# Graph-attention kernel on one core: x is also passed transposed, and the split of h and u reads SBUF instead of TensorE's output

**Profile.** The page is one execution under the profiler, slowest core; times in us unless marked ns, Lnnn a source line. Parts: engine busy times, 40 slices in busy tenths (PEclk is TensorE's granted clock), DMA queues, the critical chain, the costliest instruction groups (busy, mean ns, idle before and its releaser), DMA issues.

```text
span 264.6 us, 5563 instructions
## 1 busy us (share of the span) xinstructions
PE 253.7 (96%) x1542; PEld 206.8 (78%) x1542; DVE 230.5 (87%) x607; ACT 214.0 (81%) x389; POOL 212.0 (80%) x282
## 2 busy tenths in 40 slices
PE   7978999999999999999999999999999999999991
PEld 6957787878878877887878778788878888788790
DVE  0989879996999989899899979899899978898665
ACT  4599979897898969888897978989699879878623
POOL 1356997978499998999888989999979999996553
PEclk9999999999999999999999999999999999999997
DMA  6999744264376852667547752947628558010104
GB/s 196 331 374 354 255 162 145 92 208 147 124 233 206 267 167 65 220 218 221 159 134 230 228 172 108 277 159 222 214 48 249 167 185 266 4 41 2 40 0 123
DMA packets 34438, 46.41 MB, mean 175 GB/s; under 512 B 1648, under 2 KB 26224, under 8 KB 34416
## 3 DMA queue, kind: packets, MB, share of 16 engines
q1 hardware_dynamic: 34272, 46.14, 54.7%
q10 hardware_dynamic: 144, 0.00, 0.0%
HBM read 41.95 MB, written 4.19 MB: 174 GB/s over the span
## 4 chain that ended last, share of the span: by engine, by line
PE 91%; DVE 4%; ACT 2%; DMA 1%; issue 1%; POOL 0%; DVEq 0%; SPq 0%
PE turned L590 20%; PE S L566 18%; PE mix L617 15%; PE S L574 9%; PE mix L625 6%; PE mix L623 6%; PE mix L624 6%; PE aux L656 2%; PE aux L527 2%; PE S L617 1%; DMA x_turn<-in_x_dram 1%; DVE masked L891 1%; DVE leaky L866 1%; PE mix L514 1%; DVE probsT_lo L952 1%
## 5 line engine op out<-in xcount | busy, mean ns | idle before, releaser
L385 POOL TENSOR_SCALAR adj_sb<-adj_sb 128x1024 f32<-128x1024 int32 x64 | 78.5, 1226 | 20.0 <-DMA adj_sb<-in_adj_dram 8.7
L590 PE MATMUL turned<-ident,probs 128*128 128x128 f32 x512 | 76.7, 273 | 3.0 <-DVE probsT_lo L952 1.6
L590 PEld LDWEIGHTS turned<-ident,probs 128*128 128x128 f32 x512 | 61.3, 140 | 20.1 <-issue 7.4
L773 ACT ACTIVATE probs<-masked,negmax 128x1024 f32<-128x1024 f32 x64 | 74.4, 1162 | 1.5 <-DVE negmax L891 0.9
L765 ACT COPY leaky<-S 128x896 f32<-128x896 f32 (+7 forms) x63 | 40.4, 641 | 22.3 <-PE S L574 15.0
L952 DVE TENSOR_TENSOR probsT_lo<-turned,probsT_hi 128x512 fp32r<-128x512 f32 x64 | 43.9, 686 | 12.4 <-ACT probsT_hi L783 11.6
L866 DVE SCALAR_TENSOR_TENSOR leaky<-S,leaky 128x896 f32<-128x896 f32 (+7 forms) x63 | 45.7, 726 | 8.8 <-ACT leaky L765 8.8
L891 DVE CUSTOM_DVE_ANT_0 masked<-leaky,adj_sb,oldmin 128x896 f32<-128x896 f32 (+6 forms) x56 | 49.6, 886 | 1.3
L783 ACT CAST probsT_hi<-turned 128x512 fp32r<-128x512 f32 x64 | 38.6, 603 | 10.3 <-PE turned L590 9.9
L617 PE MATMUL mix<-probsT,x_sb 128*128 128x512 f32 x90 | 43.6, 593 | 0.0
L878 DVE CUSTOM_DVE_ANT_0 masked<-S,adj_sb 128x128 f32<-128x128 f32 (+6 forms) x56 | 38.0, 678 | 0.0
(11 more groups left out here) (93 smaller groups left out, 430.6 us busy)
## 6 DMA issues: line engine op xcount, KB each, us to landing
adj_sb<-in_adj_dram SPq DMA_DIRECT2D x31, 1024.0 KB, 5.3
x_sb<-in_x_dram SPq DMA_DIRECT2D x8, 512.0 KB, 6.3
out_dram<-normed SPq DMA_DIRECT2D x15, 256.0 KB, 5.4
x_turn<-in_x_dram SPq DMA_DIRECT2D x7, 512.0 KB, 3.8
adj_sb<-in_adj_dram SPq DMA_DIRECT2D x2, 512.0 KB, 5.6
x_turn<-in_x_dram SPq DMA_DIRECT2D x2, 256.0 KB, 3.3
out_dram<-normed SPq DMA_DIRECT2D x2, 128.0 KB, 2.1
a_sb<-in_L_gnn_a_dram SPq DMA_DIRECT2D x3, 0.5 KB, 5.9
```

Source lines behind the costliest of these rows:

```text
L385: nc.gpsimd.tensor_scalar(mask[:, t % RA], adj_sb[:, t % RA], -1.0, BIG, ALU.add, ALU.mult) \
L590: mm = nc.tensor.transpose(turned[:, half, k * P:(k + 1) * P], probs[:, t % 2, j * P:(j + 1) * P], ident[:])
L773: nc.scalar.activation(probs[:, t % 2], masked[:, t % 2], ACT.Exp, bias=negmax[:, c:c + 1], scale=-1.0, accum_out=rowsum[:, c:c + 1]).then ...
```

**Timings so far.**

| | before |
|---|---|
| median of 3 runs | 267.25 us (266.69 to 267.58) |
| profiled execution, its own time | 266.85 us |
| span of the profiled execution | 264.6 us |
| TensorE matmul (PE) busy | 253.7 us, 96% |
| VectorE (DVE) busy | 230.5 us, 87% |
| ScalarE (ACT) busy | 214.0 us, 81% |
| GpSimd (POOL) busy | 212.0 us, 80% |
| share of the chain that ended last | PE 91%, DVE 4%, ACT 2% |
| DMA | 46.41 MB, mean 175 GB/s |

**Reference program.**

```python
def _edge_scores(h, a_k):
    e = jnp.einsum('bid,bjd->bij', h * a_k[:, 0], h)
    return jax.nn.leaky_relu(e, negative_slope=LEAKY_SLOPE)
...
e_0 = _edge_scores(h, a_0)
...
scores = jnp.where(adj == 1, e_0, NEG_INF)
...
alpha = jax.nn.softmax(scores, axis=-1)
return jnp.einsum('bij,bjd->bid', alpha, h)
...
x = _layernorm(x + _L0_gnn_ref(x, adj, a_0, a_1, a_2, a_3), axis=-1)
```

**Change tried.** kernel() lays out a second copy of x as (8, 128, 1024), and the kernel loads that copy into a double buffer xT_sb in place of x_turn. TensorE's 64 transposes of x are gone, and so are their waits on aux. ScalarE makes h_hi and u_hi, and VectorE h_lo, from xT_sb in SBUF. The whole u, which ScalarE made from aux, is made by GpSimd from xT_sb, right ahead of GpSimd's own subtraction. The splits stand at other steps of the batch element. For the first element the order at the start is changed too: VectorE rounds the left half of h, ScalarE the right one, GpSimd makes the low part of u's right half, and the load of the second element's copy stands behind one more load of adjacency tiles and waits for nothing.

```diff
@@ -47,7 +47,7 @@
 PERIOD = 16
 
 
-def gat_residual_norm(nc, x, adj, a_0, a_1, a_2, a_3, out):
+def gat_residual_norm(nc, x, xT, adj, a_0, a_1, a_2, a_3, out):
     B, N, D = x.shape
     TB = N // P
     T = B * TB
@@ -62,6 +62,9 @@
 
 
     TURN, REST = 2, 11
+    U_HIGH, U_HIGH_FIRST = (0, 3), (2, 4)
+    U_LOW, U_LOW_FIRST = (1, 5), (3, 5)
+    H_SPLIT, H_SPLIT_FIRST = (2, 4), (3, 5)
     MIX, BACK, NORM, STORE = 6, 11, 15, 17
     CHECK = 2
     END = G * (NG - 1) + STORE + 1
@@ -101,7 +104,7 @@
         u_hi = sb("u_hi", [P, 2, N], F32R)
         u_lo = sb("u_lo", [P, 2, N], F32R)
         u_sb = sb("u_sb", [P, HALF])
-        x_turn = sb("x_turn", [P, TB, D])
+        xT_sb = sb("xT_sb", [P, 2, N])
         x_sb = sb("x_sb", [P, 2, TB, D])
         mixT = sb("mixT", [P, HALF])
         y = sb("y", [P, 2, G, D])
...
@@ -243,10 +245,11 @@
             if not isinstance(r, int):
                 eng.sem_inc(turns, 1)
 
-        def x_turned_in(s):
-
-            n, half = s // TB + 1, s % TB // G
-            return [(n, half)] if s % G == 1 and n < B else []
+        def halves_at(s, steady, first):
+
+            n, at = s // TB + 1, s % TB
+            steps_of = first if n == 1 else steady
+            return [(n, steps_of.index(at))] if at in steps_of and 1 <= n < B else []
 
         def leaky_cols(J, c0, c1):
 
...
@@ -290,14 +294,14 @@
             for slot in range(2):
                 sp.sem_inc(stored[slot], 16)
             for half in range(2):
-                sp.dma_start(x_turn[:, half * G:(half + 1) * G], x_b[0][:, half * G:(half + 1) * G]) \
-                    .then_inc(x_first_loaded[half], 16)
+                cols = slice(half * HALF, (half + 1) * HALF)
+                sp.dma_start(xT_sb[:, 0, cols], xT[0][:, cols]).then_inc(xT_first_loaded[half], 16)
             sp.dma_start(adj_sb[:, 0, :], adj_p[0][:, 0]).then_inc(adj_first_loaded, 16)
             sp.dma_start(adj_sb[:, 1, :], adj_p[0][:, 1]).then_inc(adj_loaded[0], 16)
-            sp.wait_ge(xT_ready, 2)
-            sp.dma_start(x_turn[:], x_b[1]).then_inc(x_turn_loaded, 16)
             for q in range(1, RA // 2):
                 sp.dma_start(adj_sb[:, 2 * q:2 * q + 2, :], adj_p[q]).then_inc(adj_loaded[q], 16)
+                if q == 1:
+                    sp.dma_start(xT_sb[:, 1], xT[1]).then_inc(xT_loaded, 16)
                 if q < 3:
                     sp.dma_start(x_sb[:, q - 1], x_b[q - 1]).then_inc(x_loaded[q - 1], 16)
             for k, a in ((1, a_1), (2, a_2), (3, a_3)):
@@ -314,9 +318,13 @@
                 n = s // TB + 2
                 if s % TB == G and n < B:
 
-                    sp.wait_ge(xT_ready, due(r, 2 * BATCHES, 2 * n))
+                    sp.wait_ge(h_lo_ready, due(r, 2 * BATCHES, 2 * (n - 1)))
                     own_turn(sp, r, sp_turn)
-                    sp.dma_start(x_turn[:], x_b[index(r, BATCHES, n)]).then_inc(x_turn_loaded, 16)
+                    sp.wait_ge(u_lo_ready, due(r, 2 * BATCHES, 2 * (n - 2) + 1))
+                    if s == G:
+                        sp.wait_ge(first_u_lo_ready, 2)
+                    own_turn(sp, r, sp_turn)
+                    sp.dma_start(xT_sb[:, n % 2], xT[index(r, BATCHES, n)]).then_inc(xT_loaded, 16)
                 if s % 2 == 0 and s + RA < T:
 
                     sp.wait_ge(masked_ready, due(r, PERIOD, s + 2))
@@ -385,10 +393,24 @@
                 nc.gpsimd.tensor_scalar(mask[:, t % RA], adj_sb[:, t % RA], -1.0, BIG, ALU.add, ALU.mult) \
                     .then_inc(mask_ready, 1)
 
+            def whole_u(r, n, half):
+
+                if n == 0:
+                    pool.wait_ge(a_loaded, 16)
+                    pool.wait_ge(xT_first_loaded[1], 16)
+                else:
+                    pool.wait_ge(u_lo_ready, due(r, 2 * BATCHES, 2 * n + half - 1))
+                    if half == 0:
+                        pool.wait_ge(xT_loaded, due(r, 16 * BATCHES, 16 * n))
+                own_turn(pool, r, pool_turn)
+                nc.gpsimd.tensor_scalar(u_sb[:], xT_sb[:, n % 2, half * HALF:(half + 1) * HALF], a_sb[:, 0:1], 1.0,
+                                        ALU.mult, ALU.mult).then_inc(u_ready, 1)
+
             def split_low_u(r, n, half):
 
                 cols = slice(half * HALF, (half + 1) * HALF)
-                pool.wait_ge(u_ready, due(r, 2 * BATCHES, 2 * n + half - 1))
+                pool.wait_ge(u_ready, due(r, 2 * BATCHES, 2 * n + half))
+                pool.wait_ge(u_hi_ready, due(r, 2 * BATCHES, 2 * n + half + 1))
                 own_turn(pool, r, pool_turn)
                 nc.gpsimd.tensor_tensor(u_lo[:, n % 2, cols], u_sb[:], u_hi[:, n % 2, cols].bitcast(F32),
                                         ALU.subtract).then_inc(u_lo_ready, 1)
@@ -462,15 +484,17 @@
                                                   rstd[:, b, k:k + 1], ALU.add, ALU.mult)
                 ins.then_inc(normed_ready, 1)
 
+            whole_u(0, 0, 1)
             make_mask(0, 0)
+            split_low_u(0, 0, 1)
             make_mask(0, 1)
 
             def step(r, s):
                 if s + 2 < T:
                     make_mask(r, s + 2)
-                for n, half in x_turned_in(s - 1 if s == G + 2 else s - 2):
-                    if s != G + 3:
-                        split_low_u(r, n, half)
+                for n, half in halves_at(s, U_LOW, U_LOW_FIRST):
+                    whole_u(r, n, half)
+                    split_low_u(r, n, half)
                 if s < T and s % TB == 4:
                     split_x(r, s // TB)
                 g, at = divmod(s - MIX, G)
@@ -513,28 +537,15 @@
                 for _ in range(count):
                     nc.tensor.transpose(mix[:, 0:P], ident[:], ident[:])
 
-            def turn_x(r, s, n, half):
-
-                to = turned[:, half] if n == 0 else aux
-                if n == 0:
-                    pe.wait_ge(x_first_loaded[half], 16)
-                elif half == 0:
-                    pe.wait_ge(x_turn_loaded, due(r, 16 * BATCHES, 16 * n))
-                if s >= BACK + 2:
-
-                    pe.wait_ge(y_ready, due(r, PERIOD, s - (BACK + 2) + G))
-                for k in range(G):
-                    mm = nc.tensor.transpose(to[:, k * P:(k + 1) * P], x_turn[:, half * G + k, :], ident[:])
-                mm.then_inc(xT_ready, 1)
-
             def first_scores():
 
                 for half, done in ((0, first_S_ready), (1, S_ready)):
                     cols = slice(half * HALF, (half + 1) * HALF)
                     if half == 0:
+                        pe.wait_ge(u_hi_ready, 1)
+                        pe.wait_ge(first_h_left_ready, 1)
+                    else:
                         pe.wait_ge(h_hi_ready, 1)
-                    else:
-                        pe.wait_ge(first_h_right_ready, 1)
                     nc.tensor.matmul(S[:, 0, cols], u_hi[:, 0, 0:P], h_hi[:, 0, cols], start=True, stop=False)
                     if half == 0:
                         pe.wait_ge(first_u_lo_ready, 1)
@@ -548,12 +559,12 @@
                 if t == 0:
                     return first_scores()
                 elif t == 1:
+                    pe.wait_ge(first_u_lo_ready, 2)
+                elif t == G:
                     pe.wait_ge(u_lo_ready, 1)
-                elif t == G:
-                    pe.wait_ge(u_lo_ready, 2)
                 elif J == 0:
                     pe.wait_ge(h_lo_ready, due(r, 2 * BATCHES, 2 * (t // TB) + 2))
-                    pe.wait_ge(u_lo_ready, due(r, 2 * BATCHES, 2 * (t // TB) + 2))
+                    pe.wait_ge(u_lo_ready, due(r, 2 * BATCHES, 2 * (t // TB) + 1))
                 if t >= 2:
 
                     pe.wait_ge(leaky_ready, due(r, PERIOD, t - 1))
@@ -579,9 +590,6 @@
 
                 if half == 0:
                     pe.wait_ge(probs_ready, due(r, PERIOD, t + 1))
-                if t == 0:
-
-                    pe.wait_ge(u_lo_ready, 2)
                 if t >= 1:
 
                     pe.wait_ge(probsT_lo_ready if half else probsT_ready, due(r, PERIOD, t))
@@ -649,18 +657,12 @@
                 if g >= 1:
 
                     pe.wait_ge(y_ready, due(r, PERIOD, G * g))
-                for n, half in x_turned_in(BACK + G * g - 2):
-
-                    pe.wait_ge(u_ready, due(r, 2 * BATCHES, 2 * n + half - 1))
                 for k in range(G):
                     mm = nc.tensor.transpose(aux[:, k * P:(k + 1) * P], mixT[:, k * P:(k + 1) * P], ident[:])
                 mm.then_inc(back_ready, 1)
 
             pe.wait_ge(consts_ready, 1)
-            keep_busy(9)
-            turn_x(0, 0, 0, 0)
-            turn_x(0, 0, 0, 1)
-            keep_busy(6)
+            keep_busy(15)
 
             def step(r, s):
                 if s < T:
@@ -675,8 +677,6 @@
                 g, q = divmod(s - MIX, G)
                 if 0 <= g < LAST_G:
                     mix_block(r, g, 2 * q)
-                for n, half in x_turned_in(s):
-                    turn_x(r, s, n, half)
```

(76 more changed lines are left out.)

**Predicted.** TensorE was taken to bound the steady part. 2.0 us at the start plus 6.6 us from the transposes, minus 4.1 us lost to GpSimd and VectorE, gave 4.5 us gained: 262.7 us, range 258.5 to 268.0 us.

**After the run.** New time over old: 1.036, so slower.

The changed kernel takes 277.0 us (median of 4 runs, 276.5 to 277.5) against 267.4 us for the kernel before (266.7 to 267.7). The ratio is 1.036, 95% interval 1.033 to 1.040: 9.6 us slower. The profiled execution took 277.45 us, with a span of 275.6 us.

A forecast was written before the change was run, and what follows sets the result against it.

The forecast's parts named there:

- GpSimd's lag and VectorE: Steady part: about half of the steady gain lost to GpSimd getting behind and VectorE's little slack, 4.1 us in the sum.
- The room for lag: Steady part: GpSimd gets behind by 1.5 to 2.5 us an element; masks made two steps ahead hide some 7 us.
- The price of the pass: GpSimd's 14 added passes over 512 columns: 0.7 to 1.2 us each, 1.4 to 2.4 us for a batch element.
- The transposes: TensorE's steady part: 14 half turns of x go, four transposes hold it about 0.47 us, at most 6.6 us gained.
- The start: Kernel start: eight transposes of 1.97 us go, first score matmul (at 6.99 us) can begin one rounding later; 2 us gained.
- The strongest way to the other side: Passes cost 1.2 us or more, VectorE's two-operand read slows GpSimd, which sets the pace after three elements: about 270 us; slower 0.18.

**Why the prediction was wrong.**

**Main cause.** The kernel became 9.6 us slower because GpSimd makes the whole u, one more pass over 512 columns for each half of a batch element. With that pass alone put back on ScalarE, the rest of the change kept, the time fell from 277.0 to 267.3 us, level with the 267.4 us of before. With such a pass alone added to the kernel before, it rose from 267.7 to 277.8 us. GpSimd was busy for only 80% of the whole span, but for 27.52 of the 31 us from 107 to 138 us, and its queue runs in program order, with several results that have a reader close behind.

**Two terms were off.** The prediction added up 8.6 us of gain, 2.0 us at the start and 6.6 us from the transposes, and took 4.1 us off for GpSimd's lag and VectorE. The kernel without GpSimd's pass prices the two apart. It was level with the kernel before (0.1 us faster by the medians, 0.4 us against the kernel before in the same series), so almost nothing of the 8.6 us arrived; and the pass cost 9.7 us in place of 4.1. Of the 14.3 us between 262.7 and 277.0 us, the gain that did not come is the larger part, 8.6 us, and the pass 5.6 us.

**The room for lag, the step that failed for the pass.** The prediction said that GpSimd gets behind by 1.5 to 2.5 us an element and that masks made two steps ahead hide some 7 us of lag in all. Over seven elements its own lag is 10.5 to 17.5 us, so 3.5 to 10.5 us are left even after 7 us of room, and it took off 4.1 us, which it called about half of the 6.6 us of steady gain (half is 3.3 us). Nor has the mask the nearest deadline. The low part of u has to be there for the next element's first tile. In the changed order of steps it ended 4.4 us ahead of that tile when ScalarE made the whole u. With GpSimd's pass it ended later and later against that kernel, by 2.2 us for the fourth element, 5.0, 7.9, 10.9 and 13.2 us for the fifth to the eighth, about 2.8 us an element. So up to the 40th tile, the last of the fifth element, the kernel was no later than the one with the pass on ScalarE, and then the room was gone: for the sixth element's first tile TensorE waited 1.5 us for the low part of u, the mix had waited 1.8 us for the low part of x, and VectorE 2.2 us for a mask, all within 6 us. In the kernel before, where this subtraction stands two steps later, 0.1 to 0.3 us lay between its end and its reader in six of seven elements, as little as where TensorE stood waiting for it, and 9.7 us of added passes cost 10.1 us.

**The price of the pass.** It was put at 0.7 to 1.2 us. Undisturbed it is 0.69 us, the low end, and its mean in the changed kernel from 107 to 229 us was 1124 ns (0.69 us at least, 1.85 us at most), so something beside it held it up; the 14 passes took 15.1 us in all. VectorE was slowed as well: the second masking operation, with two operands in SBUF, went from a mean of 886 to 1065 ns, 56 times, 10 us in all, while the eight masks of whole tiles got 3 us shorter. With the pass on ScalarE the mean was 887 ns. With the pass added to the kernel before it was 940 ns, and the loss was as large, so the slower masks are not needed to explain it. The prediction named a collision of the two engines only in its way to the slower side, and only for VectorE's new two-operand read.

**The transposes, the step that failed for the gain.** 6.6 us was forecast, from 0.47 us for four. In the kernel without GpSimd's pass, putting them back cost 6.4 us, so the size fits, with the reserve that h_lo got longer in that run too (943 to 1367 ns). The gain did not reach the end all the same: for the new reads from SBUF and the new steps the prediction took off nothing but a share of the 4.1 us, and the change costs about 6 us besides GpSimd's pass. One part of that is shown. h_lo took 0.68 us with one operand in PSUM. With both in SBUF it averaged 0.94 us at the change's steps and 1.51 us at the old steps, and the transposes of probabilities wait behind it for probsT_lo, which VectorE makes after it: TensorE waited 1.6 us for probsT_lo in the kernel before and 7.3 us in the one without GpSimd's pass. Reading PSUM again for 10 of the 14 halves, at the old steps, gave 1 to 2 us back (265.45 against 267.4 us).

**The start.** 2 us was forecast; the first score matmul came 2.35 us earlier, and the third tile was still 1.7 us ahead. At the fifth tile the lead was gone, 0.9 us behind, also where ScalarE made u (1.1 us behind). Splitting the second element earlier did not bring it back (268.1 against 267.4 us); ScalarE then waited 1.46 us for the transposed copy to land. A first event is not a gain: the sum should have followed it to the first full group of tiles.

**The rival.** The strongest way to the other side was named rightly, GpSimd setting the pace after three elements: the chain of work that ended last first lies on it from 117.8 us, in the fourth, though it cost time only from the sixth on. It was given 270 us, within a chance of 0.18 for any slower outcome.

**What stays open.** Of about 6 us that the change costs besides GpSimd's pass, h_lo's reads account for 1 to 2 us and the fill of the pipeline for 0.7 to 1.9 us (the lag at the 15th of the 64 tiles); the rest is not assigned. With the transposes put back, the kernel was 1.5 us behind the one before at the 15th tile and 7.0 us at the 63rd, so most of it goes in the steady part. In the changed kernel TensorE's granted clock was at 0.5 (1.2 of 2.4 GHz) from 18 to 24 us and from 192 to 198 us; from 16 to 18 us it had been busy for 0.92 of 2 us, and from 188 to 192 us for 2.10 of 4 us. Two of its four runs had a mean granted clock of 0.988 and 0.990, as the kernel before had (0.986 to 0.998), and took 276.5 us, so the clock is a small part of 9.6 us.

**What to carry to other kernels.**

Before work is moved to an engine, look at its busy share in the steady stretch and not over the whole span, and list every result that it makes with the time between its end and its reader's start. The smallest of these is the room, not the most generous one, and it is there once: a lag that grows with every element has to be multiplied by the number of elements before it is held against the room. Here 2.8 us an element used up 4.4 us of room by the fifth of eight elements. When an operand moves from PSUM to SBUF, look at whether VectorE's instruction then reads two SBUF operands beside a busy GpSimd: that shows in the group's mean, and which moment it hits depends on the step at which it stands.

**What the runs showed of the hardware.**

A GpSimd multiplication of 512 float32 columns by a factor from SBUF takes 0.69 us alone (687 to 693 ns, 14 times), while an addition and multiplication of 128 columns with two factors from SBUF takes 0.44 us (1.74 us for four in a row): a quarter of the columns takes well over half of the time, and scaling the short one up gave too high a price. The subtraction for u_lo waits for the pass that makes u_sb by a semaphore; in 8 of 14 places of the changed kernel it started 0.25 to 0.26 us after that pass ended and in the other six 0.07 to 0.09 us after it, as late_lo did, which waits for late_hi in the same way. What makes the difference stays open. VectorE and GpSimd hold each other up for most of an instruction, in either direction: 1.52 us for h_lo beside a mask, 1.59 us for u_lo behind h_lo, against 0.68 and 1.28 us alone.
